# Moving the MLP's first row scaling one slot earlier, and half of the last slot's softmax scaling to GpSimd

### What does this kernel compute?

```python
# x (16, 100, 512), ctx (16, 361, 512); 16 heads of 32
a = layer_norm(ctx)                                  # layer 0
attn = softmax(mask((x @ Wq.T) @ (a @ Wk.T).T * scale))     # per head, 100 x 361
x = x + tanh(gate) * ((attn @ (a @ Wv.T)) @ Wo.T)

q = layer_norm(x) @ q_w + q_b                        # layer 1
attn = softmax(mask(q @ (ctx @ k_w + k_b).T * scale))
hidden = x + (attn @ (ctx @ v_w + v_b)) @ cproj_w + cproj_b

y = layer_norm(hidden)                               # MLP
out = hidden + gelu(y @ fc_w + fc_b) @ proj_w + proj_b      # 512 -> 2048 -> 512
```

### Which lines change?

Three things move. The MLP's first rows get their statistics in steps 6 to 9 of slot 30 (before: 12 to 15), the aggregate in step 10 (before: step 0 of slot 31), and the scaling in steps 13 and 14 of slot 30 (before: 1 and 2 of slot 31). In slot 31 GpSimd scales the probabilities of the eight even heads, with a semaphore of its own, and the subtractions for the turned rows' low parts are put between them. The first down weights (pieces 2 and 3, into `wv`) are split in steps 4 and 5 of slot 32, beside the last output projection (steps 6 and 7), where the MLP block split them at its start before.

```diff
-FIRST_SPLIT_AT = {(NS - 2, 9): 0, (NS - 2, 10): 1}
-FIRST_STATS_AT, FIRST_AGGR_AT = {(NS - 2, 12): 0, (NS - 2, 13): 1, (NS - 2, 14): 2, (NS - 2, 15): 3}, (NS - 1, 0)
-FIRST_SCALE_AT = {(NS - 1, 1): (0, 1), (NS - 1, 2): (2, 3)}
+FIRST_SPLIT_AT = {(NS - 2, 9): 0, (NS - 2, 10): 1, (NS, 4): 2, (NS, 5): 3}
+FIRST_STATS_AT, FIRST_AGGR_AT = {(NS - 2, 6): 0, (NS - 2, 7): 1, (NS - 2, 8): 2, (NS - 2, 9): 3}, (NS - 2, 10)
+FIRST_SCALE_AT = {(NS - 2, 13): (0, 1), (NS - 2, 14): (2, 3)}
 FIRST_T_AT = {3: 0, 6: 1, 9: 2, 12: 3}
+FIRST_LO_AT = {5: 0, 8: 1, 11: 2, 14: 3}
...
+def scaled_by_pool(y, hh):
+
+    return y.at == NS - 1 and hh % 2 == 0
...
                 if s.at == NS - 1:
-                    for c in range(C):
-                        mlp_start.turned_to_lo(pool, 0, c)
+                    for h in range(H):
+                        if scaled_by_pool(s, h):
+                            pool.wait_ge(rec_done, H * s.n + h + 1)
+                            pool.tensor_tensor(p[:, h % 4, 0:S], p[:, h % 4, 0:S], p_rec[:, h % 4:h % 4 + 1].broadcast_to([T, S]), ALU.mult).then_inc(p_by_pool, 1)
+                        if h in FIRST_LO_AT:
+                            mlp_start.turned_to_lo(pool, 0, FIRST_LO_AT[h])
...
                     if (s.at, h) in FIRST_SPLIT_AT:
-                        act.wait_ge(q_made, NS)
-                        mlp_start.split_hi(act, FIRST_SPLIT_AT[s.at, h], w_hi["q"], w_stage)
+                        i = FIRST_SPLIT_AT[s.at, h]
+                        if i // 2 == 0:
+                            act.wait_ge(q_made, NS)
+                        else:
+                            act.wait_ge(v_made, KT * NS)
+                        mlp_start.split_hi(act, i, w_hi[WN[i // 2]], w_stage)
...
-                    if y.real:
+                    if y.real and not scaled_by_pool(y, hh):
                         dve.wait_ge(rec_done, H * y.n + hh + 1)
                         dve.tensor_scalar(p[:, hh % 4, 0:S], p[:, hh % 4, 0:S], p_rec[:, hh % 4:hh % 4 + 1], None, ALU.mult).then_inc(p_done, 1)
...
                     if (s.at, h - 1) in FIRST_SPLIT_AT:
-                        mlp_start.split_lo(dve, FIRST_SPLIT_AT[s.at, h - 1], w_hi["q"], w_lo["q"], w_stage)
+                        i = FIRST_SPLIT_AT[s.at, h - 1]
+                        mlp_start.split_lo(dve, i, w_hi[WN[i // 2]], w_lo[WN[i // 2]], w_stage)
...
                     if y.real:
-                        pe.wait_ge(p_done, H * y.n + hh + 1)
+                        if scaled_by_pool(y, hh):
+                            pe.wait_ge(p_by_pool, hh // 2 + 1)
+                        else:
+                            pe.wait_ge(p_done, H * y.n + (hh // 2 + 1 if y.at == NS - 1 else hh + 1))
...
-            for i in (2, 3):
-                m.split_hi(act, i, w_hi[i // 2], stages)
             groups(act, body)
...
-            for i in (2, 3):
-                m.split_lo(dve, i, w_hi[i // 2], w_lo[i // 2], stages)
             groups(dve, body)
```

More of the change, by code:

```diff
@@ L259, in attention_layers @@
             sem("cT_done"), sem("xT_done"), sem("q_done"), sem("qT_done"), sem("kT_done"))
-        masked, rec_done, p_done = sem("masked"), sem("rec_done"), sem("p_done")
+        masked, rec_done, p_done, p_by_pool = sem("masked"), sem("rec_done"), sem("p_done"), sem("p_by_pool")
         ao32_done, ao_done, o_done = sem("ao32_done"), sem("ao_done"), sem("o_done")
```

### What did one profiled run look like?

One profiled execution on the slowest core, in us unless ns is written; L12 is line 12 of the kernel. 1 busy time (PEld: TensorE's weight loads), 2 busy tenths in 40 slices (PEclk: granted clock), 3 DMA queues, 4 the chain that ended last, 5 costly groups with the idle time before them and its releaser, 6 DMA issues. The chain is left out here.

```text
span 1446.1 us, 32506 instructions
## 1 busy us (share of the span) xinstructions
PE 1400.7 (97%) x10624; PEld 1222.3 (85%) x10624; DVE 906.7 (63%) x2844; ACT 882.2 (61%) x2219; POOL 255.3 (18%) x291
## 2 busy tenths in 40 slices
PE   4899999999999999999999999999998899999998
PEld 3788888888888888788888888888887699999997
DVE  4677777777777777787777677777777554232311
ACT  4677777777776777676666666667666553232322
POOL 2222222222222222122212111111111101010100
PEclk9999999999999999999999999999999799999999
DMA  7877777777777778777777777778778250202010
GB/s 177 151 127 120 117 119 125 123 122 123 123 126 123 124 140 181 152 119 122 138 132 133 126 118 125 126 127 127 128 145 145 76 162 14 57 6 62 1 45 23
DMA packets 113630, 163.77 MB, mean 113 GB/s; under 512 B 14686, under 2 KB 86366, under 8 KB 113566
## 3 DMA queue, kind: packets, MB, share of 16 engines
q1 hardware_dynamic: 113566, 162.93, 63.2%
HBM read 62.23 MB, written 9.83 MB: 50 GB/s over the span
## 5 line engine op out<-in xcount | busy, mean ns | idle before, releaser
L474 ACT ACTIVATE p<-p,p_min 100x361 f32<-100x361 f32 x512 | 306.5, 599 | 200.1 <-DVE p_min L582 196.5
L582 DVE CUSTOM_DVE_ANT_0 p<-scores,mask_add 100x361 f32<-100x361 f32 x512 | 264.9, 517 | 9.1 <-PE scores L747 9.0
L801 PEld LDWEIGHTS turned<-ident,p 100*121 100x121 f32 x1536 | 224.2, 186 | 44.0 <-issue 13.8
L532 ACT COPY pT<-turned 121x300 f32<-121x300 f32 x512 | 208.4, 407 | 83.2 <-PE turned L801 82.0
L801 PE MATMUL turned<-ident,p 100*121 100x100 f32 x1536 | 252.7, 274 | 5.9 <-DVE p L642 5.1
L560 DVE RECIPROCAL p_rec<-p_sum 100x1 f32<-100x1 f32 x512 | 82.1, 160 | 261.1 <-PE scores L747 242.0
L642 DVE TENSOR_SCALAR p<-p,p_rec 100x361 f32<-100x361 f32 x512 | 241.7, 472 | 0.3
L747 PE MATMUL scores<-k_st,q_st 96*100 96x362 f32 x512 | 200.3, 391 | 3.1 <-DMA q_st<-qT_hi 2.4
L688 PE MATMUL work<-turned_hi,wk_hi 128*128 128x362 f32 x512 | 170.1, 332 | 1.3 <-POOL turned_lo L415 1.3
L688 PE MATMUL work<-turned_lo,wk_hi 128*128 128x362 f32 x512 | 169.5, 331 | 0.0
L688 PE MATMUL work<-turned_hi,wk_lo 128*128 128x362 f32 x512 | 168.5, 329 | 0.0
(11 more groups left out here) (167 smaller groups left out, 2788.8 us busy)
## 6 DMA issues: line engine op xcount, KB each, us to landing
k_st<-kT_hi SPq DMA_DIRECT2D x256, 181.0 KB, 5.9
k_st<-kT_lo SPq DMA_DIRECT2D x128, 181.0 KB, 7.1
q_st<-qT_hi SPq DMA_DIRECT2D x64, 200.0 KB, 5.3
ctx_in<-in_ctx SPq DMA_DIRECT2D x16, 726.0 KB
ctx_in<-in_ctxT SPq DMA_DIRECT2D x16, 726.0 KB
q_st<-qT_lo SPq DMA_DIRECT2D x32, 200.0 KB, 5.1
hidden<-x_out SPq DMA_DIRECT2D x32, 200.0 KB
stage<-in_fc_w SPq DMA_DIRECT2D x8, 512.0 KB, 6.8
```

What stands on the lines that cost most here:

```text
L474: act.activation(p[:, h % 4, 0:S], p[:, h % 4, 0:S], ACT.Exp, bias=p_min[:, h % 4:h % 4 + 1], scale=-1.0, accum_out=p_sum[:, h % 4:h % 4 + ...
L532: act.copy(pT[:, g % 2, :, j, :], turned[0:KR, hh % 2, 0:KT * T].rearrange("p (k t) -> p k t", k=KT)).then_inc(pT_done, 1)
L582: dve.tensor_tensor_reduce(out=p[:, h % 4, 0:S], in0=scores[0:T, h % 2, 0:S], in1=mask_add[:, s.odd, :], scale=-SCALE, scalar=BIG, op0=ALU ...
L801: last = pe.transpose(turned[0:KR, hh % 2, k * T:(k + 1) * T], p[:, hh % 4, k * KR:(k + 1) * KR], ident[0:T, 0:T])
```

### How fast was the old version?

| | |
|---|---|
| median of 3 runs | 1449.92 us (1447.14 to 1452.1) |
| profiled execution | 1447.84 us, its span 1446.1 us |
| granted TensorE clock, mean | 0.99 |
| busy in the span: TensorE / VectorE / ScalarE / GpSimd | 97% / 63% / 61% / 18% |
| last slot's first mask on VectorE | 1103.09 us |
| first matmul of the MLP | 1146.27 us |

### What happened to the run time?

The kernel needs nearly the same time, 0.47% more.

The changed kernel took 1456.16 us (median of 6, 1452.83 to 1457.35) against 1448.51 us of the kernel before (median of 6; the 1449.92 us ahead of the prediction was the median of the first 3); the ratio is 1.0047, 95% interval 1.0032 to 1.0063. It is slower, by about 7 us.

What follows compares the result with a forecast made beforehand. In the last slot VectorE and the per-head chain, not matmul volume, were taken to bind. Terms -4 (last slot), -0.6 (down weights) and +2.5 us (stall) made about -2, or 1447.5; predicted 1447.2 us, range 1442.5 to 1451.5.

Steps and rivals of the forecast that it cites:

- the size of the stall: Slot 30, step 6: in-order VectorE stalls about 4 us for the rows' load; queued work covers part, leaving about 2.5 us.
- the landing at 1087: Slot 30: the rows' load, issued at 1075.78 behind 1 MB of weights, was estimated to land near 1087 us.
- its way to the other side: Strongest slower case: rows near 1090, TensorE stall 5.5 us, half clock 2 us, gain down to 2 us; about 1455 us.
- "slower": The outcome of a changed kernel slower than before by more than 0.3%; chance 0.11.
- Its fourth step: Last part of the slower case: GpSimd's scalings eat the last slot's gain down to 2 us.
- the gain in the last slot: Last slot (1103 to 1135 us): 4 us booked for row scalings leaving VectorE and less half clock on TensorE.
- at least 3 us of row scalings: Last slot: the four row scalings leave VectorE, saving at least 3 us; the first two alone took 1.96 us.
- 1.7 us of half clock: Last slot, 1115 to 1120 us: about 1.7 us of TensorE's half-clock stretch should go (0.34 of 5 us).
- The down weights: MLP start: splitting them early removes the 0.62 us idle before the first mlp_down; booked at 0.6 us.
- GpSimd's eight scalings: Last slot: GpSimd takes eight scalings off VectorE, booked at nothing; a 100x361 operation costs 1.13 us against VectorE's 0.40.

Runs made afterwards that it cites:

- the second kernel with that order: The kernel before with statistics, aggregate and row scaling in slot 30 and the rows' load ahead of the weights; 1450.61 us, ratio 1.0000.

### Why was the prediction wrong?

**The main cause.** The forecast was 1447.2 us, within 0.3% of before; measured were 1456.16 us, 1.0047 of before. The first row statistics were put into VectorE's in-order program at a point that it reached 7.14 us before the rows that they read had landed. In that wait TensorE, which had run without a gap there before the change, idled 5.48 us and then ran 4.2 us at half clock, which cost another 2.11 us: 7.6 us in slot 30, the last full attention slot but one. The kernel before with the statistics alone moved to those steps had nearly the same ratio, 1.0048 (1.0033 to 1.0063). The changed kernel with the rows loaded a slot earlier had no wait and 0.9980 (0.9969 to 0.9991); with the statistics moved behind the landing, and two of the four row scalings back in the last slot, it had 0.9965 (0.9954 to 0.9977).

**The step that failed: the size of the stall.** The mechanism was right: the prediction saw the wait, and its sum held 2.5 us of lost TensorE time for it, from a wait of 4 us on VectorE. The 2.5 us measured 7.6. The prediction estimated the landing at 1087, from the mask, which is queued behind the rows and three smaller loads and reached GpSimd at 1091.92. The changed kernel's rows landed at 1088.23, with its slot 30 2.03 us earlier, so at 1090.3 by the time scale of the kernel before: only 1.7 us ahead of the mask, and 3.3 us behind the estimate. No row led from the mask to 1087. If loads land in the order of their issue, the mask's row allowed a stall of up to 8.8 us (1083.1 to 1091.92); the sum used one point below that as if it were measured.

**The clock was left out of the sum.** The sum put the half clock behind the stall at nothing; it cost 2.11 us. The prediction had it only in its way to the other side (rows near 1090, a stall of 5.5 us for TensorE, 2 us for the clock, a gain cut to 2 us: about 1455 us). The first three of these happened nearly number by number, and "slower" had a chance of 0.11. Its fourth step, that GpSimd's scalings eat the gain, did not: with these scalings alone moved the last slot was 0.32 us shorter. The Trainium skill, "TensorE: Matmul & The Clock Gate", section "What's actually happening", says that the default state is throttled and that activity releases the throttle; the trace agrees: granted 1.00 up to the idle stretch, 0.50 for the 4.2 us behind it, 0.97 after. (A slip of arithmetic changes nothing here: -2.1 us on 1449.92 is 1447.8, where the prediction wrote 1447.5 and then 1447.2.)

**A second step that failed, the gain in the last slot: 4 us booked, 1.24 us measured.** The booking was made of at least 3 us of row scalings (they took 1.96 and 0.98 us, 2.94 in all) and 1.7 us of half clock. Taking the row scalings off VectorE there does not remove TensorE's wait for a scaled head. It was 2.91 us before, and 2.92 us with statistics, aggregate and row scaling moved early, the load issued sooner and nothing else changed, where the slot shrank by only 0.61 us. Ahead of that head's scaling VectorE copies the turned rows, behind ScalarE, and takes the attention output's low part; neither moved. What shortened the wait to 2.07 us in the changed kernel was the other part of the change, GpSimd's: it alone gave 2.06 us. GpSimd's subtraction then no longer ran beside the awaited scaling, which took 0.41 us in place of 1.17.

The half clock grew where the prediction had it shrink: behind the wait TensorE ran at half clock for 6.3 us in the changed kernel, against some 3.4 us before (0.66 granted over 5 us). In the two kernels without the wait for the rows (the rows loaded a slot earlier; the statistics behind the landing) the slot was 27.88 and 28.57 us, 3.5 and 2.8 us below before, with no half-clock stretch and one of 3.2 us behind the same idle time. TensorE was busy 23.65 us in the first of them and 26.19 us in the changed kernel, with 209 matmul records in each; so in these single executions most of the booked size was in reach, and the clock took more than half of that. The stretch from the last slot's last reciprocal to the MLP gave 1.00 us back: 0.81 of it are the last output projection, which stayed at half clock nearly to its end.

**The down weights: right where it was booked, not in the sum.** The early split was put at 0.6 us; the first mlp_down came 0.79 us sooner behind the first mlp_up, and the MLP was 0.90 us shorter. But the stretch just ahead, into which the split moved, was 12.70 to 13.18 us in the four kernels measured with the early split and 11.82 to 12.41 in the four without it. Both stretches together took 311.65 us before and 311.75 in the changed kernel, so no net gain is shown. No kernel had the early split alone, so the cause of the longer stretch stays open.

**GpSimd: right that it costs nothing net, too dear in price.** GpSimd's eight scalings were booked at nothing: alone they gave 0.9988 (0.9977 to 0.9999). They took 0.79 us each, not the 1.13 us of GpSimd's first mask operation on the same shape, which reads bytes; the second one, on float32, already showed the 0.79 before the change:

```profile
1093.13 0.79 POOL L423 TENSOR_TENSOR mask_add<-mask_add,big 100x361 f32<-100x361 f32 x1
```

### What carries over to other kernels?

Work that reads a load must stand behind the landing in an in-order program, and a load that nobody waits for has no landing in the trace (the rows' load had none in the kernel before). Take the next load behind it that someone does wait for as the late end, and cost the move by that. It is no strict bound: in the kernel before, a load of 2 KB issued behind 1 MB of weights (`ln_g`, 1073.8) landed after 8.6 us, at 1082.4, while the second half of the weights (1073.3) took 10.5 us, to 1083.8. Where the stalled engine feeds a full TensorE, put the half-clock stretch behind the idle time into the sum: here it was 2.11 us on 5.48. Work taken off an engine in a latency-bound stage gains only what that stage's waits end on; look first at what stands directly ahead of the awaited operation, and at what runs beside it on another engine.

### What did the runs show of the hardware?

The place in the queue hardly changed the rows' landing. 800 KB on 100 partitions took 14.5 us from issue to landing behind 1 MB of weights (14.4 in the kernel before with the statistics alone moved) and 14.0 us ahead of them (14.0 again in the second kernel with that order), while the weights' own landing went from 7.8 and 10.5 us to 15.2 and 18.6. The line for the weights' stage tile, in the changed kernel with the rows' load issued ahead of the weights (the changed kernel itself has 7.8/9.2/10.5):

```profile
DMA to landing us min/median/max: 15.2/16.9/18.6
```

The Trainium skill, "DMA: Bandwidth & Descriptors", section "Why a DMA increments its semaphore by 16 and not by 1", says that a copy of 100 partitions goes to 10 engines and one of 128 to 16. No run here shows the DMA engines one by one, so it stays open whether that is why the rows are slow.

The same idle time does not always cost the clock the same. In the last slot TensorE idled 2.07 us in the changed kernel and went on at half clock at once, for 6.3 us. It idled 2.07 and 2.06 us in two variants of it, then ran the same matmuls: with the rows loaded a slot earlier at full clock (first fence), with the statistics behind the landing at full clock for 1.5 us and at half clock from about 1115.4 to 1118.6 (second). Windows (length, busy times of TensorE, its weight loads, VectorE, ScalarE and GpSimd, then granted clock, DMA share, GB/s):

```profile
1113.70:1116.00 2.30, 2.30 (x12) 1.82 (x13) 1.97 (x7) 1.61 (x5) 1.77 (x2) 1.00 1.09 130
1116.00:1118.00 2.00, 2.00 (x18) 1.39 (x18) 1.08 (x5) 1.27 (x3) 0.18 (x2) 1.00 1.03 253
```
```profile
1113.70:1116.00 2.30, 2.13 (x10) 1.71 (x11) 1.97 (x8) 1.60 (x5) 1.58 (x2) 0.87 1.09 132
1116.00:1118.00 2.00, 2.00 (x9) 1.51 (x9) 0.41 (x1) 0.04 (x1) 0.21 (x1) 0.50 1.03 273
```

So a gain or loss of some 2 us in such a slot can be the clock's doing, and no run here shows what decides it.

A VectorE scaling of 100x361 float32 took 0.40 us by itself, and 1.17 us where it ran beside a GpSimd subtraction of 1.29 us (in the kernel before, and in the one with statistics, aggregate and row scaling moved early).
